# Scans over two states at once, final states copied by ScalarE

**Profiler page.** One profiled execution on the slowest core, in us unless ns is written; L12 is line 12 of the kernel. 1 busy time (PEld: TensorE's weight loads), 2 busy tenths in 40 slices (PEclk: granted clock), 3 DMA queues, 4 the chain that ended last, 5 costly groups with the idle time before them and its releaser, 6 DMA issues.

```text
span 3832.7 us, 30860 instructions
## 1 busy us (share of the span) xinstructions
PE 3090.5 (81%) x8572; PEld 1626.5 (42%) x8572; DVE 2815.3 (73%) x3248; ACT 1536.0 (40%) x2418; POOL 1707.7 (45%) x710
## 2 busy tenths in 40 slices
PE   3688768889788889988888898888889986656687
PEld 1334333468333333753333356533333762222265
DVE  5556474244599999359999964699999359999934
ACT  2222313033455555325555533355555324444321
POOL 4032230000277776006777720377776008778800
PEclk9798888989799999998999999899999987777798
DMA  5031110023011111511111133111111510000042
GB/s 219 1 104 55 55 60 11 34 94 104 33 37 42 42 48 42 191 58 51 43 42 42 42 107 122 68 43 42 42 42 45 177 64 7 9 9 12 9 148 85
DMA packets 82142, 237.80 MB, mean 62 GB/s; under 512 B 10182, under 2 KB 18944, under 8 KB 81920
## 3 DMA queue, kind: packets, MB, share of 16 engines
q1 hardware_dynamic: 72832, 203.10, 15.6%
q0 software_dynamic: 9216, 33.56, 2.6%
HBM read 203.06 MB, written 33.55 MB: 62 GB/s over the span
## 4 chain that ended last, share of the span: by engine, by line
DVE 38%; PE 25%; issue 11%; ACT 3%; DVEq 2%; POOL 0%; DMA 0%; ACTq 0%; POOLq 0%; SPq 0%
DVE l_ps L1467 28%; PE l_ps L1103 14%; PE l_ps L1001 8%; DVE l_g L1488 7%; PE l_ps L1086 1%; PE l_ps L1014 1%; DVE l_state L1486 1%; PE l_ps L995 1%; ACT l_ps L1274 1%; DVE l_stats L1357 0%; DVE l_xl L1408 0%; ACT L1279 0%; ACT L1209 0%; DVEq L1483 0%; DVEq L1467 0%
## 5 line engine op out<-in xcount | busy, mean ns | idle before, releaser
L975 POOL TENSOR_TENSOR l_dBu<-l_s,l_rep 128x2048 f32<-128x2048 f32 x256 | 1159.3, 4529 | 202.7 <-DVE l_ps L1467 202.4
L1086 PE MATMUL l_ps<-l_g,l_ident 128*128 128x512 f32 x1664 | 913.5, 687 | 379.0 <-DVE l_g L1488 379.0
L1274 ACT ACTIVATE l_ps<-l_s,l_cols 128x512 f32<-128x512 f32 x1024 | 677.2, 683 | 906.3 <-DVE l_g L1488 893.5
L1014 PE MATMUL l_ps<-l_xT,l_ring 128*128 128x512 f32 x1536 | 713.6, 604 | 19.1 <-ACT l_u L1209 19.1
L1086 PEld LDWEIGHTS l_ps<-l_g,l_ident 128*128 128x128 f32 x1664 | 337.6, 214 | 919.6 <-DVE l_g L1488 529.6
L1488 DVE TENSOR_TENSOR l_g<-l_ps,l_rep 128x1024 f32<-128x1024 f32 x512 | 623.0, 1217 | 9.8 <-DVE l_ps L1467 0.5
L1467 DVE TENSOR_TENSOR_SCAN l_ps<-l_ps,l_state,l_dBu 128x512 f32<-128x512 f32 x512 | 629.1, 1274 | 0.2
L1467 DVE TENSOR_TENSOR_SCAN l_ps<-l_ps,l_dBu 128x512 f32<-128x512 f32 x512 | 597.5, 1212 | 0.2
L1014 PEld LDWEIGHTS l_ps<-l_xT,l_ring 128*128 128x128 f32 x1536 | 296.3, 195 | 418.8 <-issue 375.4
L967 POOL TENSOR_TENSOR l_s<-l_s,l_u 128x512 f32<-128x512 f32 x64 | 81.7, 1276 | 860.0 <-DVE l_rep L1454 860.0
L960 POOL TENSOR_TENSOR l_g<-l_g 128x512 f32<-128x512 f32 x192 | 243.8, 1270 | 16.5 <-POOL l_s L967 9.6
(11 more groups left out here) (198 smaller groups left out, 3939.5 us busy)
## 6 DMA issues: line engine op xcount, KB each, us to landing
l_ring<-in_w_in SPq DMA_DIRECT2D x128, 512.0 KB, 3.5
l_w_out_rows<-in_w_out SPq DMA_DIRECT2D x64, 512.0 KB, 3.8
gated_y<-l_u SPq DMA_DIRECT2D x64, 256.0 KB, 2.0
l_yr<-gated_y SPq DMA_DIRECT2D x64, 256.0 KB, 2.7
l_g<-in_scales SPq DMA_DIRECT2D x32, 512.0 KB, 4.0
residual<-l_H SPq DMA_DIRECT2D x16, 512.0 KB, 2.6
l_s<-residual SPq DMA_DIRECT2D x16, 512.0 KB, 4.5
l_H<-residual SPq DMA_DIRECT2D x16, 512.0 KB, 5.3
```

The costliest lines, as they stand in the source:

```text
L975: nc.gpsimd.tensor_tensor(dBu[:, q % 2, :, :], du[:, par, :].unsqueeze(1).to_broadcast([P, 4, BANK]), rep[:, 4 * q:4 * q + 4, :], ALU.mult ...
L1014: ins = nc.tensor.matmul(ps[:, bank, :], ring[:, slot, P * k:P * k + P], xT[:, k, :], start=(k == 0), stop=(k == KT - 1))
L1086: ins = nc.tensor.matmul(ps[:, YB, :], ident[:], g[:, p % 4, n, :], start=(at_ == 0 and n == 0), stop=(at_ == 7 and n == 1))
L1274: nc.scalar.activation(ps[:, HB + n % 4, :], delta[:, par, :], ACT.Exp, scale=column(j, A_0 + n))\
```

**Old kernel.**

- time, median of 3 runs: 3831.93 us (3827.22 to 3835.64)
- profiled execution, its own time: 3834.53 us
- its span: 3832.7 us
- VectorE (DVE) busy: 2815.3 us (73%)
- TensorE (PE) busy: 3090.5 us (81%)
- ScalarE (ACT) busy: 1536.0 us (40%)
- GpSimd (POOL) busy: 1707.7 us (45%)
- scans of units 0 and 2 (L1467, without state): 512, 597.5 us
- scans of units 1 and 3 (L1467, with state): 512, 629.1 us

**Reference program.**

```python
def step(state, xs):                       # one token; per channel d (2048) and state n (16)
    d_t, B_t, C_t, u_t = xs
    dA = jnp.exp(d_t[..., None] * A)
    state = dA * state + (d_t * u_t)[..., None] * B_t[:, None, :]
    y_t = jnp.einsum('bdn,bn->bd', state, C_t)
    return (state, y_t)
...
y = y + u * D_param
y = y * jax.nn.silu(gate)
return y @ W_out.T
```

**Patch.** In units that begin a row, a pair of states is scanned by one instruction over 1024 columns; the decay in the first column of the second state is zero, so that nothing is carried over from the first. ScalarE writes that zero and leaves this column out of the exponential. The copy of the final states moves from VectorE to ScalarE, which waits for the pair's multiplication, copies, waits for the copy, and then overwrites the bank. The semaphore `s_scan` counts pairs in all units.

```diff
                     for n in range(NS):
+                        start = n % 2 if K % 2 == 0 else 0
                         if n % 2 == 0:
                             act.wait_ge(s_g, m * 8 + (n // 2 + 1))
-                        nc.scalar.activation(ps[:, HB + n % 4, :], delta[:, par, :], ACT.Exp, scale=column(j, A_0 + n))\
-                            .then_inc(s_dA, 1)
+                            if K % 2 == 0 and (early >= 1 or n >= 4):
+                                keep_state(j if n >= 4 else j - 1, (n // 2 - 2) % 8)
+                                act.wait_ge(s_state, (m - K // 2 * DT) * 8 + (n // 2 - 1))
+                        if start:
+                            nc.scalar.activation(ps[:, HB + n % 4, 0:1], zero[:], ACT.Copy)
+                        nc.scalar.activation(ps[:, HB + n % 4, start:], delta[:, par, start:], ACT.Exp,
+                                             scale=column(j, A_0 + n)).then_inc(s_dA, 1)
...
+                def keep_state(j, p):
+
+                    h2 = ps[:, HB + 2 * (p % 2):HB + 2 * (p % 2) + 2, :]
+                    nc.scalar.activation(state[:, bass.ds(j, 1), 2 * p:2 * p + 2],
+                                         h2[:, :, BANK - 1:BANK].rearrange("p n a -> p a n"), ACT.Copy)\
+                        .then_inc(s_state, 1)
...
+                    def scan_pair(p):
+
+                        dve.wait_ge(s_dA, m * NS + (2 * p + 2))
+                        if p % 2 == 0:
+                            dve.wait_ge(s_dBu, m * 4 + (p // 2 + 1))
+                        h2 = ps[:, HB + 2 * (p % 2):HB + 2 * (p % 2) + 2, :].rearrange("p n t -> p (n t)")
+                        b2 = dBu[:, (p // 2) % 2, 2 * (p % 2):2 * (p % 2) + 2, :].rearrange("p n t -> p (n t)")
+                        nc.vector.tensor_tensor_scan(h2, h2, b2, 0.0, ALU.mult, ALU.add).then_inc(s_scan, 1)
 
                     for p in range(8):
-                        scan(2 * p)
-                        scan(2 * p + 1)
+                        if hf:
+                            scan(2 * p)
+                            scan(2 * p + 1).then_inc(s_scan, 1)
+                        else:
+                            scan_pair(p)
...
                         h2 = ps[:, HB + 2 * (p % 2):HB + 2 * (p % 2) + 2, :]
-                        if hf == 0:
-                            nc.vector.tensor_copy(state[:, bass.ds(j, 1), 2 * p:2 * p + 2],
-                                                  h2[:, :, BANK - 1:BANK].rearrange("p n a -> p a n"))
                         tt_(g[:, p % 4, :, :], h2, rep[:, NS + 2 * p:NS + 2 * p + 2, :], ALU.mult).then_inc(s_g, 1)
```

More of the change, by code:

```diff
@@ L690, in layer1 @@
         eps6 = sb("l1_eps6", [P, 1])
+        zero = sb("l1_zero", [P, 1])
         rlen = sb("l1_rlen", [SSM, 1])
@@ L800, in layer1 @@
         s_scan = sem("scan")
+        s_state = sem("state")
         s_g = sem("g_s")
@@ L939, in _ @@
             nc.gpsimd.memset(eps6[:], RMS_EPS).then_inc(s_const, 1)
+            nc.gpsimd.memset(zero[:], 0.0).then_inc(s_const, 1)
             nc.gpsimd.memset(block1[:], 0.0).then_inc(s_const, 1)
-            pool.wait_ge(s_const, 5)
+            pool.wait_ge(s_const, 6)
             for r0, r1, n in ((0, DT_RANK, DT_RANK), (B_ROW, C_ROW, NS), (C_ROW, SSM, NS)):
@@ L973, in states @@
                             fold(j, q - 2)
-                        pool.wait_ge(s_scan, m * NS + (q * 4 + 4))
+                        pool.wait_ge(s_scan, m * 8 + (q * 2 + 2))
                         nc.gpsimd.tensor_tensor(dBu[:, q % 2, :, :], du[:, par, :].unsqueeze(1).to_broadcast([P, 4, BANK]),
@@ L986, in _ @@
             pe.sem_inc(s_sum, 8)
-            pe.wait_ge(s_const, 11)
+            pe.wait_ge(s_const, 12)
             def transposes(t, src, x_done):
@@ L1107, in scan_banks_free @@
                 def scan_banks_free(t, K=K, more=more):
+                    if t == 0 and K % 2 == 0:
+                        pe.wait_ge(s_state, (K // 2 + 1) * DT * 8)
                     if t == YB // 2:
@@ L1149, in _ @@
         def _(act):
-            act.wait_ge(s_const, 11)
+            act.wait_ge(s_const, 12)
             act.wait_ge(s_w, 16 * 2)
@@ L1310, in _ @@
                     silu_gate(K + 1, DT - 2)
+                    if K % 2 == 0:
+                        act.wait_ge(s_g, K * DT * 8 + DT * 8 + 2)
+                        keep_state(DT - 1, 6)
+                        keep_state(DT - 1, 7)
                     take_u(K + 1, DT - 1)
@@ L1346, in _ @@
         def _(dve):
-            dve.sem_inc(s_scan, 8)
+            dve.sem_inc(s_scan, 4)
             dve.sem_inc(s_g, 2)
             dve.sem_inc(s_yt, 1)
-            dve.wait_ge(s_const, 11)
+            dve.wait_ge(s_const, 12)
             dve.wait_ge(s_w, 16 * 2)
@@ L1455, in _ @@
                 dve.wait_ge(s_repa, K * NS + NS)
+                if hf:
+                    dve.wait_ge(s_state, (K // 2 + 1) * DT * 8)
                 if more and K % 2:
@@ L1465, in scan @@
                             dve.wait_ge(s_dBu, m * 4 + (n // 4 + 1))
[L1466 to L1469, removed]
-                    for p in range(8):
-                        scan(2 * p)
-                        scan(2 * p + 1)
+                        past = state[:, bass.ds(j, 1), n:n + 1].rearrange("p a n -> p (a n)")
+                        return nc.vector.tensor_tensor_scan(ps[:, HB + n % 4, :], ps[:, HB + n % 4, :],
+                                                            dBu[:, (n // 4) % 2, n % 4, :], past, ALU.mult, ALU.add)
+                    def scan_pair(p):
[5 more added lines that the diff above has]
+                        nc.vector.tensor_tensor_scan(h2, h2, b2, 0.0, ALU.mult, ALU.add).then_inc(s_scan, 1)
+                    for p in range(8):
+                        if hf:
+                            scan(2 * p)
+                            scan(2 * p + 1).then_inc(s_scan, 1)
+                        else:
+                            scan_pair(p)
                         if p == 1 and early >= 1:
@@ L1482, in scan_tile @@
                         dve.wait_ge(s_sum, m * 8 + (ORDER_Y.index((p + 4) % 8) + 1 + (8 if p >= 4 else 0)))
-                        dve.wait_ge(s_scan, m * NS + (2 * p + 2 + 8))
+                        dve.wait_ge(s_scan, m * 8 + (p + 1 + 4))
                         h2 = ps[:, HB + 2 * (p % 2):HB + 2 * (p % 2) + 2, :]
-                        if hf == 0:
-                            nc.vector.tensor_copy(state[:, bass.ds(j, 1), 2 * p:2 * p + 2],
-                                                  h2[:, :, BANK - 1:BANK].rearrange("p n a -> p a n"))
                         tt_(g[:, p % 4, :, :], h2, rep[:, NS + 2 * p:NS + 2 * p + 2, :], ALU.mult).then_inc(s_g, 1)
```

**Predicted.** VectorE was taken to set the pace of the scan stage in units that begin a row; 15 us lost in 28 tiles with Silus against 4 us gained elsewhere made it about 12 us slower: 3844 us, range 3820 to 3862.

**After the run.** New time over old: 1.0017, so close to no change.

| | before | changed |
|---|---|---|
| median of 20 runs | 3833.97 us | 3839.99 us |
| range of the runs | 3827.22 to 3838.45 us | 3838.14 to 3844.85 us |
| ratio to before, 95% interval | | 1.0017, 1.0010 to 1.0024 |
| span of the profiled execution | 3832.7 us | 3837.0 us |
| VectorE busy | 2815.3 us | 2788.2 us |

The kernel became 6.0 us slower, while VectorE, which sets the pace of the scan stages, lost 27.1 us of busy time.

What follows compares the result with a forecast made beforehand.

Steps and rivals of the forecast that it cites:

- The wait at pair 2: Units that begin a row: the joint scan starts at 1320.43, VectorE is ready at 1318.98, a stall of 1.45 us a tile.
- What ScalarE got to do: Ahead of pair 2's second decay: two state copies with waits and two zero writes, 2 x 0.33 + 2 x 0.1 = 0.86 us.
- ready for pair 2: VectorE, 0.22 us earlier by two pairs' savings, would be ready for pair 2's joint scan at 1318.98.
- The number of tiles that wait: Tiles with Silus, where the joint scan of pair 2 stalls: 14 in each of two units.
- The saving: On VectorE in units that begin a row: 0.11 us a pair, 0.9 us a tile, 28 us over 32 tiles.
- The joint scan itself: VectorE, each pair: merging two scans of 2.33 us together into one was estimated to save 0.04 us.
- Leaving out the state copy: VectorE, each pair: the copy lasts 0.16 us but holds the multiplication back by 0.07 us, which is saved.
- units 1 and 3 were taken as untouched: The forecast sum had no term for the units that do not begin a row.
- the two large terms: Units 0 and 2: VectorE's saving, 0.9 us a tile, against the stall at pair 2, 1.45 us a tile with Silus.
- The way to a faster kernel that the prediction named: Small ScalarE operations hide behind neighbours, the stall stays small: most of 28 us kept, about 3808 us; faster by over 0.2%: 0.21.

**Why the prediction was right, and which terms were off.**

**The cause.** In the units that begin a row (0 and 2 of four), VectorE saved 32.4 us over the eight pairs of states of each tile and lost 33.9 us at one of them, pair 2. Its joint scan of pair 2 needs both decays of the pair, and the second stands on ScalarE behind two Silus, two table loads and parts of softplus; 26 tiles wait there, 31.8 us of idle time. With pair 2 alone scanned by two instructions the kernel took 3819.86 us, 20 us below the changed kernel's 3839.99 and 14 below the kernel before. What the changed kernel lost beyond that came from the way its semaphore counts scans: with the scans counted by states as before it took 3834.45 us, level with the kernel before (3833.96).

**The wait at pair 2, forecast at 1.45 us a tile: right.** It measured 1.40 us in the looped tiles. The step from the trace of before was to see that the second decay came 0.27 us after the pair's first scan had begun, which did no harm while the second scan started more than a microsecond later. That the size fits so well is partly luck, for two misses cancel. What ScalarE got to do was forecast at 0.86 us ahead of that decay and measured 0.70: one of the zero writes fell into a gap and was free. VectorE was forecast to be ready for pair 2 0.22 us sooner after pair 7's multiplication, and was 0.31 us sooner (8.58 us after it instead of 8.89).

**The two halves together cost more than each alone.** With only ScalarE's copies the kernel took 3818.24 us: the 0.6 us of extra work vanish in the slack of the second single scan. With only the joint scans it took 3843.29 us, with 0.57 us lost at pair 2. Together they lose 1.40: the joint scan gives up the slack, so the two copies ahead of the decay are paid in full (0.61 us), and VectorE, without its own copies, comes to pair 2 another 0.22 us sooner and waits that much longer.

**The number of tiles that wait, 28, was too high.** The last tile of a unit has no softplus between its decays and doesn't wait, and the three tiles of a unit that are written out instead of looped wait 0.85 us instead of 1.33. Part of that is that a copy with its wait holds ScalarE for some 0.20 us there (1474.78 to 1474.97, 1468.80 to 1469.00) and for 0.31 us in the loop. Idle time plus 0.08 us of lost overlap for each wait is 31.8 + 26 x 0.08 = 33.9 us, where 28 x 1.45 = 40.6 was forecast.

**The saving, forecast at 0.11 us a pair and 28 us in all, was a little low.** The scan stages of units 0 and 2 grew by 1.5 us with 33.9 us of waits in them, so 33.9 - 1.5 = 32.4 us were saved, 0.13 us a pair. The joint scan itself was priced well: 2.29 us against 2.33 for two. Leaving out the state copy brings up to 0.19 us where the multiplication follows at once, not only the 0.07 that stood between copy and multiplication: at pair 0 of a looped tile scan to multiplication went from 2.55 us (1311.44 to 1313.99) to 2.32 (1309.94 to 1312.26), and 0.04 of these 0.23 are the scan's.

**The step that failed: units 1 and 3 were taken as untouched.** They grew by 3.1 us, and the sum had no term for it. The change counts finished scans by pairs in all units, and with that the multiplication in some pairs of the looped tiles stands behind two waits and starts 0.07 us later (2.56 us after its scans instead of 2.49). With the scans counted by states again, units 1 and 3 gave 3.4 us back.

So the forecast of 12 us slower (3844 us, range 3820 to 3862) met 6.0, with the right mechanism at pair 2 but a sum that was off. In units 0 and 2 the two large terms nearly cancel: +1.5 us where +12 was forecast. That the kernel became measurably slower at all is due to the way of counting, which wasn't foreseen; without it the joint scans with ScalarE's copies came out even. The right direction is luck to that extent. The forecast gave 0.53 to slower by over 0.2% and 0.26 to within 0.2%; the ratio of 1.0017 (1.0010 to 1.0024) lies in the less likely of the two by its middle, and its interval reaches into the other. The way to a faster kernel that the prediction named, ScalarE's small operations hiding behind their neighbours, does exist, but only without the joint scan at pair 2.

**What to carry to other kernels.**

Before two operations are merged, look at what the later one was waiting for: the merged one starts when the last input of both is there, and any slack that the second had is gone. Price the merge at the place in the loop where the producer is busiest, not at the mean pair, and test the halves of a change apart: here one half alone is worth 16 us and the other costs 9, both with the scans counted by pairs. No run joined the better half, ScalarE's copies, with the old way of counting. A change of how a semaphore counts can change where the compiler puts the waits, also in code that looks untouched, so compare the compiled order in all stages.

**What was not expected of the hardware.**

- An operation's start depends on the waits ahead of it. A multiplication that waits only for the scan just ahead of it starts 0.03 us after the scan ends (1309.94 + 2.29 to 1312.26); with a second wait, 0.11 us after (1306.41 + 2.28 to 1308.80). Where another operation stands between them, so that the scan has long ended, the multiplication starts 0.08 us before that operation ends (1315.60 + 0.72 to 1316.24). The Trainium skill, VectorE: DVE Perf Modes, section "The DRAIN you can't avoid", says of a chain of copies that the semaphore costs nothing extra. No run here has such a chain, but here waits do cost: the second one some 0.07 us where the multiplication follows its scan at once.
- Switching ScalarE's table took 1.31 us, from the end of the last decay (1311.17 + 0.67) to the start of the Silu at 1313.15, and 1.28 of it is the load. The Trainium skill, ScalarE: Activation LUTs, section "What ACT_TABLE_LOAD costs", gives about 1283 ns for the load, and the trace agrees; the further 1380 ns that it adds for each switch don't show here.
- A one-column write on ScalarE lasts 0.15 to 0.17 us, but put off the next operation by 0.09 us (1311.08 to 1311.17), and by nothing where that one had to wait for the softplus part ahead of it.
